# A cross-attention and FP4 feed-forward layer: every engine's order written anew, and Silu in place of tanh and a gating operation from the third unit on

## The chip, the cores and the metric

The kernel runs on the 8 cores of one Trainium2 chip, each with 4 of the 32 batches. Nothing is exchanged between cores. The metric is the device time of one execution in microseconds, that of the slowest core. Engine names are those of the profile: PE (TensorE), DVE (VectorE), ACT (ScalarE), POOL (GpSimd), SP (SyncE, which issues all transfers).

## The reference

For each batch, x has 100 rows of 256 and ctx 361 rows of 256. With 16 heads of 16:

```python
x = x + relu(softmax(layernorm(x) @ ctx^T per head + mask) @ ctx -> heads joined @ wo_w.T + wo_b)
g = fp4_linear(layernorm(x), w_gate)        # 704 wide
y = fp4_linear(layernorm(x), w_up)
x = x + fp4_linear(silu(g) * y, w_down)
```

`fp4_linear` first rounds both of its operands: each block of 16 values is divided by its scale (largest magnitude over 6), rounded to the grid 0, 0.5, 1, 1.5, 2, 3, 4, 6, and multiplied by the scale again. Everything is float32.

## The kernel before, in words

**Attention.** A batch b goes through PE as 16 `max_scores(b, h)` (a 100x361 product whose row maximum DVE takes with `read_max(b, h)`, two banks of PSUM in turn), then 12 `scores(b, n)` (a 128x400 transposed product with the negated maxima as an extra row, two banks), each followed by `exponentials(b, n)` on ACT, then three `attend(b, kt)`, `sum_rows(b)`, `turn_reciprocals(b)`, `normalize_att(b)` on DVE and `project(b)`; `middle(b)` on DVE gives the new x and its moments. The products are in float16: keys and queries are split into a high and a low part, cast on ACT (`high_keys`, `high_queries`), subtracted on POOL (`low_keys`, `low_queries`), and SP copies the keys' parts into `key_stack` with four or eight small transfers per call of `stack_keys(b, part)`. `stack_max(b)` copies the negated maxima into the extra row.

**Weights.** Each of w_gate, w_up and w_down (i = 0, 1, 2; 768, 768 and 704 KB) is loaded by SP, then goes through `w_maxima` (DVE), `w_invert` (DVE), `w_ratio` (POOL), `w_abs` (ACT), `w_round` and `w_grid` (DVE), `w_dequantize` (POOL), and four `turn_weights(i, n)` (PE), copied by `w_copy(i, n)` (ACT).

**Feed-forward.** A batch's normalized x takes the like path (`f_deviations` on POOL, `normalize_x` on ACT, `maxima`, `invert`, `take_ratio`, `magic`, `round_of`, `grid_of`, `dequantize`, `turn_x`, `copy_x`). The 704 columns are done in two halves of 352; a half of a batch is a unit u, eight in all. Unit u is `gate_product(u)`, `up_product(u)` on PE; `take_tanh(u)` on ACT, tanh(g/2) out of PSUM; `gated(u)` on DVE, (tanh + 1) * g; `value_h(u)`, 0.5 times that times `up`; the rounding path; `turn_h(u)`, `copy_h(u)` and half of `down(b)`; `result(b)` adds x and `store(b)` sends it off.

**Order.** Each engine runs a list of these calls written out by hand and waits on semaphores inside each, so an instruction that waits holds up all behind it on its engine. PE shares banks of PSUM between uses: a call's `after=(...)` names the copy that has to be over first. `fill(n)` issues n idle products into a spare bank. A flag read from the mask picks between a version without and one with mask; the inputs take the one without.

`normalize_x`, `take_tanh`, `gated`, `value_h` and the lists are what the change and the steps below speak of.

Of the kernel before, what the change touches and what calls it, by code (L numbers as in the profile page):

```python
# [15 lines left out]
H = 16  # L16
# [44 lines left out]
PROBS = 6  # L61

# [6 lines left out]
def xattn_ffn(nc, x, keys_3, keys_t, values, mask, wo_t_in, w_gate, w_up, w_down, out):  # L69
    stack = ExitStack()  # L70
    with stack:
# [63 lines left out]
        def wide_tiles(what, over):  # L135
# [33 lines left out]
            gate_ready up_ready tanh_ready h_gated part_summed y_ready stored""".split()  # L169
# [48 lines left out]
        def _(sp):  # L218
# [92 lines left out]
        def _(pool):  # L311
# [86 lines left out]
            low_queries(0)  # L398
            low_key_stacks(1)
            low_keys(1)  # L400
            q_deviations(1)
# [3 lines left out]
            w_ratio(0)  # L405
            low_queries(3)
            w_scale_of(0)
# [12 lines left out]
            w_dequantize(2)  # L420
            take_ratio("x", 1)
            scale_of("x", 1)
            scale_of("h", 0)
            take_ratio("h", 0)
            scale_of("h", 1)
            dequantize("x", 1)
            take_ratio("h", 1)
            f_deviations(2)
            dequantize("h", 0)
            scale_of("x", 2)  # L430
            take_ratio("x", 2)
            dequantize("h", 1)
            take_ratio("h", 2)
            dequantize("x", 2)
            scale_of("h", 2)
            f_deviations(3)
            take_ratio("h", 3)
            scale_of("h", 3)
            scale_of("x", 3)
            take_ratio("x", 3)  # L440
            dequantize("h", 2)
            scale_of("h", 4)
            take_ratio("h", 4)
            take_ratio("h", 5)
            dequantize("x", 3)
            scale_of("h", 5)
            dequantize("h", 3)
            dequantize("h", 4)
            dequantize("h", 5)
            take_ratio("h", 6)  # L450
            scale_of("h", 6)
# [6 lines left out]
        def _(act):  # L458
# [108 lines left out]
            normalize_queries(0)  # L567
            high_queries(0)
            sum_mask()
            mask_queries(0, 0)  # L570
            high_key_stacks(0)
# [3 lines left out]
            high_keys(2)  # L575
# [3 lines left out]
            high_queries(2)  # L579
            normalize_queries(3)  # L580
            mask_queries(1, 0)
            turned_max(0)
            mask_queries(1, 1)
            high_queries(3)
            mask_queries(2, 0)
            w_abs(0)
            mask_queries(2, 1)
            for n in range(0, 12):
                exponentials(0, n)
            mask_queries(3, 0)  # L590
            w_copy(0, 0)
            copy_att(0)
            mask_queries(3, 1)
            w_copy(0, 1)
            high_keys(3)
            turned_max(1)
            w_copy(0, 2)
            w_copy(0, 3)
            w_abs(1)
            for n in range(0, 6):  # L600
                exponentials(1, n)
            normalize_x(0)
            for n in range(6, 10):
                exponentials(1, n)
            turned_max(2)
            for n in range(10, 12):
                exponentials(1, n)
            copy_att(1)
            w_copy(1, 0)
            for n in range(0, 2):  # L610
                exponentials(2, n)
            w_copy(1, 1)
            for n in range(2, 4):
                exponentials(2, n)
            w_copy(1, 2)
            exponentials(2, 4)
            magic("x", 0)
            for n in range(5, 7):
                exponentials(2, n)
            w_copy(1, 3)  # L620
            for n in range(7, 9):
                exponentials(2, n)
            w_abs(2)
            exponentials(2, 9)
            copy_x(0)
            for n in range(10, 12):
# [8 lines left out]
            for n in range(4, 6):  # L635
                exponentials(3, n)
            magic("x", 1)
            for n in range(6, 9):
                exponentials(3, n)
            magic("h", 0)  # L640
            for n in range(9, 12):
                exponentials(3, n)
            copy_x(1)
            w_copy(2, 0)
            magic("h", 1)
            copy_att(3)
            normalize_x(2)
            take_tanh(2)
            magic("x", 2)
            take_tanh(3)  # L650
            magic("h", 2)
            copy_x(2)
            w_copy(2, 1)
            normalize_x(3)
            take_tanh(4)
            w_copy(2, 2)
            magic("h", 3)
            take_tanh(5)
            w_copy(2, 3)
            magic("x", 3)  # L660
            copy_h(0)
            copy_h(1)
            magic("h", 4)
            magic("h", 5)
            copy_h(2)
            copy_x(3)
            take_tanh(6)
            take_tanh(7)
# [9 lines left out]
        def _(dve):  # L678
# [99 lines left out]
            def value_h(u):  # L778
                dve.wait_ge(s["h_gated"], u + 1)
# [645 lines left out]
```

## Time and profile before

| | |
|---|---|
| median of 3 runs | 133.92 us (133.82 to 134.12) |
| profiled execution | 135.25 us, span 133.4 us on core 1, the slowest |
| spans of the cores 0 to 7 | 126.7, 133.4, 125.1, 129.4, 128.6, 126.3, 131.1, 126.0 us |
| busy on core 1 | PE 115.5 us, DVE 93.0, ACT 68.2, POOL 59.4 |

The span runs from the first to the last instruction of a core. The profiled execution's time is 1.85 us more than its span. PE's busy share counts pipelined products, so it is not PE at its peak; the granted clock says at which of its two levels PE ran.

### The profile page before, as it was taken

What the parts mean: (1) busy time and instruction counts of PE and PEld (TensorE: products, weight loads), DVE (VectorE), ACT (ScalarE), POOL (GpSimd) and SP (SyncE); (2) the same over time, 40 slices, a digit from 0 to 9 for tenths busy, and PEclk for the clock granted to TensorE, in tenths of its full rate; (3) what the DMA queues carried; (4) which work ended last, traced back from release to release, by engine and by line L of the source; (5) the groups of instructions that cost most, each with busy time, mean ns of one, the idle gap of its engine ahead of it and who ended that gap; (6) DMA issues with size and microseconds to landing.
All of it is one profiled execution on the core that took longest, in us unless ns stands there. A gap on an engine that the chain in (4) does not pass through costs nothing.

```text
span 133.4 us, 2790 instructions; the slowest of 8 cores (125.1 to 133.4 us)
## 1 busy us (share of the span) xinstructions
PE 115.5 (87%) x1040; PEld 72.5 (54%) x1040; DVE 93.0 (70%) x198; ACT 68.2 (51%) x139; POOL 59.4 (45%) x87
## 2 busy tenths in 40 slices
PE   5983799898891999994999999599999999799891
PEld 2541333344571766653686767257766556457670
DVE  4005889999837766795898878856578887776611
ACT  0594836588773534267495864255823563324120
POOL 3320398491340860069127335534365565457500
PEclk9999559999999655899999999869999999999999
DMA  3899984234297012260000000000000000100111
GB/s 57 229 230 247 376 270 103 70 74 137 73 283 296 0 29 70 63 227 1 5 0 0 5 1 2 5 0 0 5 0 0 0 0 7 31 2 0 31 36 36
DMA packets 5667, 10.01 MB, mean 75 GB/s; under 512 B 1024, under 2 KB 3852, under 8 KB 5652
## 3 DMA queue, kind: packets, MB, share of 16 engines
q1 hardware_dynamic: 5652, 9.80, 25.9%
q8 instruction: 10, 0.16, 0.5%
q14 instruction: 5, 0.04, 0.1%
HBM read 7.69 MB, written 0.41 MB: 61 GB/s over the span
## 4 chain that ended last, share of the span: by engine, by line
PE 55%; SPq 14%; DMA 13%; DVE 6%; issue 4%; ACT 3%; POOL 2%; POOLq 0%
PE psum L1044 16%; SPq L259 11%; PE psum L1078 8%; DMA key<-in_keys 8%; PE psum L1013 6%; DMA w_raw<-in_w_up 5%; PE psum L1096 5%; PE psum L1035 5%; PE psum L1119 4%; PE psum L986 3%; PE psum L1003 2%; PE psum L993 2%; DVE x_inv L733 2%; POOL f_shift L331 2%; PE psum L955 1%
## 5 line engine op out<-in xcount | busy, mean ns | idle before, releaser
L704 DVE TENSOR_REDUCE neg_max<-psum 100x1 f32<-100x361 f32 x64 | 31.9, 525 | 5.4 <-PE psum L1096 4.0
L518 ACT ACTIVATE probs<-psum 128x400 f32<-128x400 f32 (+1 forms) x48 | 22.0, 502 | 14.0 <-PE psum L1119 13.6
L955 PE MATMUL psum<-ones 128*128 128x361 f16 x87 | 25.9, 391 | 2.2 <-POOL minus_one L317 1.4
L1096 PE MATMUL psum<-key_stack,query_stack 96*100 96x361 f16 x64 | 23.6, 389 | 3.4 <-DVE neg_max L704 2.9
L1044 PE MATMUL psum<-wgu,x_t 128*100 128x352 f32 x64 | 22.9, 493 | 2.1 <-DVE w_raw L776 1.5
L1119 PE MATMUL psum<-query_stack,key_stack 97*128 97x200 f16 (+1 forms) x96 | 15.1, 261 | 2.3 <-ACT probs L518 1.9
L1096 PEld LDWEIGHTS psum<-key_stack,query_stack 96*100 96x100 f16 x64 | 8.4, 139 | 13.5 <-DVE neg_max L704 11.2
L1044 PEld LDWEIGHTS psum<-wgu,x_t 128*100 128x100 f32 x64 | 10.4, 176 | 8.9 <-issue 3.1
L955 PEld LDWEIGHTS psum<-ones 128*128 128x128 f16 x87 | 10.5, 123 | 7.1 <-issue 2.5
L1119 PEld LDWEIGHTS psum<-query_stack,key_stack 97*128 97x128 f16 (+1 forms) x96 | 8.4, 112 | 8.3 <-ACT probs L518 4.8
L370 POOL TENSOR_TENSOR w_raw<-w_g,w_scale 128x1536 f32<-128x1536 f32 (+1 forms) x3 | 8.2, 2735 | 8.8 <-DVE w_g L751 8.7
L1078 PE MATMUL psum<-wd,key 128*100 128x256 f32 (+1 forms) x48 | 11.3, 383 | 0.8 <-ACT key L560 0.5
L1035 PE MATMUL psum<-probs,val_ones 128*17 128x100 f32 (+1 forms) x384 | 10.6, 250 | 0.3 <-ACT probs L518 0.3
L504 ACT ACTIVATE query_stack<-psum,head_mask 96x400 f16<-96x400 f32 x16 | 8.5, 583 | 3.1 <-PE psum L970 2.9
L393 POOL TENSOR_TENSOR w_g<-w_g,h_scale 100x352 f32<-100x352 f32 x8 | 6.6, 835 | 6.6 <-DVE w_g L762 6.6
L1078 PEld LDWEIGHTS psum<-wd,key 128*100 128x100 f32 (+1 forms) x48 | 7.7, 166 | 3.4 <-ACT key L560 0.9
L1035 PEld LDWEIGHTS psum<-probs,val_ones 128*17 128x17 f32 (+1 forms) x384 | 7.8, 97 | 2.8 <-ACT probs L518 1.7
L360 POOL TENSOR_TENSOR w_raw<-w_raw,w_inv 128x1536 f32<-128x1536 f32 (+1 forms) x3 | 8.2, 2733 | 2.5 <-DVE w_inv L735 2.5
L384 POOL TENSOR_TENSOR w_raw<-w_raw,h_inv 100x352 f32<-100x352 f32 x8 | 6.7, 835 | 3.6 <-DVE h_inv L735 3.5
L1013 PE MATMUL psum<-wo_t,att_raw 128*100 128x256 f32 x32 | 8.2, 401 | 0.0
L554 ACT ACTIVATE w_g<-psum 100x352 f32<-100x352 f32 x8 | 3.7, 464 | 8.7 <-PE psum L1044 8.7
L680 DVE BATCH_NORM_STATS2 q_stats<-x_in 100x6 f32<-100x256 f32 x4 | 1.7, 414 | 8.3 <-DMA x_in<-in_x 8.3
(91 smaller groups left out, 181.3 us busy)
## 6 DMA issues: line engine op xcount, KB each, us to landing
val_ones<-in_values SPq DMA_DIRECT2D x4, 408.0 KB, 8.4
key<-in_keys SPq DMA_DIRECT2D x2, 541.5 KB, 8.9
key_t<-in_keys_t SPq DMA_DIRECT2D x3, 361.0 KB, 10.4
key_stack<-k_hi SPq DMA_DIRECT2D x24, 45.1 KB, 2.0
w_raw<-in_w_gate SPq DMA_DIRECT2D x1, 768.0 KB, 12.0
w_raw<-in_w_up SPq DMA_DIRECT2D x1, 768.0 KB, 7.3
w_raw<-in_w_down SPq DMA_DIRECT2D x1, 704.0 KB, 4.1
mask_t<-in_mask SPq DMA_DIRECT2D x1, 541.5 KB
```

Source lines behind the costliest of these rows:

```text
L259: sp.dma_start(dst, src[PAIR * j:PAIR * (j + 1), :, :]).then_inc(k_stacked[b][part], 16)
L360: nc.gpsimd.tensor_tensor(by_block(w_raw[i][:, :]), by_block(w_raw[i][:, :]), per_block(w_inv[i][:, :], P, w_n[i]), ALU.mult).then_inc(s[" ...
L504: nc.scalar.activation(query_stack[0:ROWS3, b % STACKS, k * JS:(k + 1) * JS, c, :], q_turn.rearrange("p (a q) -> p a q", a=JS), ACT.Copy, ...
L518: nc.scalar.activation(probs[(KT * b + kt) % PROBS][0:rows, j, :, :].rearrange("p g q -> p (g q)"), psum[0:rows, SCORE + n % SCORE_BANKS, ...
L704: nc.vector.tensor_reduce(neg_max[b % 2][:, h:h + 1], psum[0:S, MAXB + (H * b + h) % MAX_BANKS, 0:L], AX.X, ALU.max, negate=True).then_inc ...
L955: nc.tensor.matmul(psum[:, SPARE, 0:L], ones[:, 0:P], ones[:, 0:L], start=True, stop=True)
L1013: last = nc.tensor.matmul(proj_bank, att[b][:, g, :], wo_t[:, g, :], start=(g == 0), stop=(g == GS - 1))
L1035: last = nc.tensor.matmul(att_bank[PAIR * j:PAIR * j + VW, g * S:(g + 1) * S], val_ones[b][0:rows, kt, h * VW:(h + 1) * VW], probs[(KT * b ...
L1044: last = nc.tensor.matmul(dst[u], x_t[b % slots["x"]][:, k, :], wgu[:, k, cols], start=(k == 0), stop=(k == HALVES - 1))
L1078: last = nc.tensor.matmul(down_bank[b], h_t[u % slots["h"]][0:rows, k, :], wd[0:rows, part * PT + k, :], start=(part == 0 and k == 0), sto ...
L1096: last = nc.tensor.matmul(dst, query_stack[0:SPLIT_ROWS, b % STACKS, a, c, :], key_stack[0:SPLIT_ROWS, b % STACKS, a, :], start=True, stop ...
L1119: last = nc.tensor.matmul(dst, key_stack[0:used, b % STACKS, a, n0:n0 + rows], query_stack[0:used, b % STACKS, a, :, :].rearrange("p c q - ...
```

## The change

The lists of all five engines are put in another order. The amount of work is the same, but for one idle product less (50 for 51 in the branch that runs), and for the units from the third on: there ACT computes Silu itself, `gated` is dropped, and `value_h` multiplies by 1.0 in place of 0.5.

```diff
+TANH_UNITS = 2
...
+            def take_silu(u):
+                act.wait_ge(s["gate_ready"], u + 1)
+                if u >= slots["h"]:
+                    act.wait_ge(s["h_gridded"], u - slots["h"] + 1)
+                nc.scalar.activation(silu[u % slots["h"]][:, :], gate[u], ACT.Silu).then_inc(s["silu_ready"], 1)
...
             def value_h(u):
-                dve.wait_ge(s["h_gated"], u + 1)
+                if u < TANH_UNITS:
+                    dve.wait_ge(s["h_gated"], u + 1)
+                else:
+                    dve.wait_ge(s["silu_ready"], u - TANH_UNITS + 1)
...
-                nc.vector.scalar_tensor_tensor(val["h"][i][:, :], silu[i][:, :], 0.5, up[u], ALU.mult, ALU.mult).then_inc(s["h_valued"], 1)
+                nc.vector.scalar_tensor_tensor(val["h"][i][:, :], silu[i][:, :], 0.5 if u < TANH_UNITS else 1.0, up[u], ALU.mult, ALU.mult).then_inc(s["h_valued"], 1)
```

PE's wait "gate" is on `silu_ready` for those units. SP's list:

```diff
             load_keys(1)
-            load_values(3)
             load_weight(0)
             load_keys(2)
-            load_projection()
             stack_ones()
+            load_values(2)
+            load_values(1)
+            load_values(3)
             stack_keys(1, 0)
             stack_keys(1, 1)
             stack_keys(2, 0)
             stack_max(0)
-            load_values(0)
+            load_keys(3)
             stack_keys(2, 1)
             load_weight(1)
-            load_keys(3)
-            load_values(2)
-            load_values(1)
+            load_values(0)
+            load_projection()
+            stack_keys(3, 1)
             stack_max(1)
             stack_keys(3, 0)
-            stack_keys(3, 1)
+            stack_max(2)
             load_weight(2)
-            stack_max(2)
             stack_max(3)
```

POOL's list, first half:

```diff
+            low_keys(3)
+            w_ratio(1)
             w_scale_of(1)
-            w_ratio(1)
-            low_keys(3)
+            w_dequantize(1)
             f_deviations(0)
-            w_dequantize(1)
+            take_ratio("x", 0)
             scale_of("x", 0)
-            take_ratio("x", 0)
-            w_scale_of(2)
-            w_ratio(2)
             dequantize("x", 0)
             f_deviations(1)
-            w_dequantize(2)
+            w_ratio(2)
+            w_scale_of(2)
             take_ratio("x", 1)
             scale_of("x", 1)
+            dequantize("x", 1)
+            w_dequantize(2)
```

ACT's list, from the second batch on: `normalize_x(0)` stands after all twelve `exponentials(1, n)` and `w_copy(1, 0)`, no longer after the sixth; `high_keys(3)` after `exponentials(0, 1)`, no longer after all of batch 0's and two `w_copy`; and from the end of batch 2's exponentials:

```diff
             turned_max(3)
-            normalize_x(1)
+            w_abs(2)
             take_tanh(0)
+            magic("x", 1)
             copy_att(2)
-            for n in range(0, 4):
+            for n in range(0, 8):
                 exponentials(3, n)
```

DVE's list: `w_round(0)` and `w_grid(0)` come after `read_max(1, 4)` and `read_max(1, 5)`, before it was after `read_max(1, 9)` and `read_max(1, 10)`; `w_maxima(1)` after `read_max(2, 0)`, before it was after `read_max(1, 14)`; and from the last maxima on:

```diff
+            maxima("x", 1)
             turned_max16(3)
+            invert("x", 1)
             w_round(2)
-            maxima("x", 1)
+            round_of("x", 1)
+            reciprocal_sums(2)
+            grid_of("x", 1)
             w_grid(2)
-            reciprocal_sums(2)
-            invert("x", 1)
             gated(0)
+            normalize_att(2)
             value_h(0)
-            normalize_att(2)
```

PE's list: `scores(0, n)` begin after `max_scores(1, 7)` (before: after `max_scores(1, 11)`) and are spread between maxima of batches 1 and 2; the three `attend(0, kt)` follow all of them; `gate_product(1)` comes after `scores(3, 7)` and `attend(3, 0)`, before it came after `scores(3, 3)`.

## Rows read from the trace of the kernel before

**Rows 1.** The page: span, then PE's busy tenths and its granted clock in 40 slices.
```profile
span 133.4 us, 2790 instructions; the slowest of 8 cores (125.1 to 133.4 us)
...
PE   5983799898891999994999999599999999799891
...
PEclk9999559999999655899999999869999999999999
```
**Rows 2.** Timeline of PE, core 1: start, us, engine, line, operation, out and in, [idle before, releaser].
```profile
43.16 0.36 PE L1096 MATMUL psum<-key_stack,query_stack 96*100 96x361 f16 x1 [2.68 <-DVE neg_max L704]
...
61.88 0.38 PE L1119 MATMUL psum<-query_stack,key_stack 97*105 97x200 f16 x2 [1.70 <-ACT probs L518]
...
85.11 2.35 PE L1044 MATMUL psum<-wgu,x_t 128*100 128x352 f32 x4 [1.49 <-DVE w_raw L776]
...
95.79 1.43 PE L1044 MATMUL psum<-wgu,x_t 128*100 128x352 f32 x4
```
**Rows 3.** The same timeline of PE, core 5.
```profile
54.77 0.38 PE L1119 MATMUL psum<-query_stack,key_stack 97*105 97x200 f16 x2 [1.70 <-ACT probs L518]
...
78.00 2.64 PE L1044 MATMUL psum<-wgu,x_t 128*100 128x352 f32 x4 [1.49 <-DVE w_raw L776]
...
88.64 1.43 PE L1044 MATMUL psum<-wgu,x_t 128*100 128x352 f32 x4
```
**Rows 4.** The same timeline of PE, core 2.
```profile
78.60 1.40 PE L1044 MATMUL psum<-wgu,x_t 128*100 128x352 f32 x4 [1.49 <-DVE w_raw L776]
...
87.59 1.43 PE L1044 MATMUL psum<-wgu,x_t 128*100 128x352 f32 x4
```
**Rows 5.** Timeline of DVE, core 1: `w_maxima(1)`, the first half of `invert("x", 1)`.
```profile
40.91 1.75 DVE L728 TENSOR_REDUCE w_scale<-w_raw 128x96 f32<-128x1536 f32 x1 [3.11 <-DMA w_raw<-in_w_up]
...
82.14 2.16 DVE L733 TENSOR_SCALAR x_inv<-x_scale 100x16 f32<-100x16 f32 x1
```
**Rows 6.** Timeline of DVE, core 5: `w_maxima(1)`.
```profile
37.38 1.75 DVE L728 TENSOR_REDUCE w_scale<-w_raw 128x96 f32<-128x1536 f32 x1
```
**Rows 7.** Timeline of SP's queue, core 1: start of issue, us of issue, line, what.
```profile
29.35 1.62 SPq L229 DMA_DIRECT2D val_ones<-in_values  x1
...
33.56 0.57 SPq L232 DMA_DIRECT2D w_raw<-in_w_up  x1
34.17 0.43 SPq L226 DMA_DIRECT2D key_t<-in_keys_t  x1
34.64 2.38 SPq L229 DMA_DIRECT2D val_ones<-in_values  x2
```
**Rows 8.** The page's transfers: what, queue, count, KB each, median us to landing.
```profile
val_ones<-in_values SPq DMA_DIRECT2D x4, 408.0 KB, 8.4
...
w_raw<-in_w_up SPq DMA_DIRECT2D x1, 768.0 KB, 7.3
```
**Rows 9.** Timeline of POOL, core 1.
```profile
57.92 0.19 POOL L326 TENSOR_TENSOR f_shift<-f_moment,minus_one 100x1 f32<-100x1 f32 x1
...
58.77 2.04 POOL L331 TENSOR_TENSOR f_shift<-f_shift,f_rstd 100x1 f32<-100x1 f32 x1
...
81.68 2.59 POOL L370 TENSOR_TENSOR w_raw<-w_g,w_scale 128x1408 f32<-128x1408 f32 x1 [3.65 <-DVE w_g L751]
```
**Rows 10.** Groups by form, core 1: ... count | busy us, mean ns | idle before.
```profile
L529 ACT ACTIVATE w_g<-w_raw 128x1408 f32<-128x1408 f32 x1 | 1.4, 1378 | 0.0
...
L704 DVE TENSOR_REDUCE neg_max<-psum 100x1 f32<-100x361 f32 x64 | 31.9, 525 | 5.4 <-PE psum L1096 4.0
...
L776 DVE SCALAR_TENSOR_TENSOR w_raw<-w_g,psum 100x352 f32<-100x352 f32 x8 | 4.0, 497 | 2.8 <-ACT w_g L554 2.6
...
L751 DVE SCALAR_TENSOR_TENSOR w_g<-w_g,w_raw 128x1408 f32<-128x1408 f32 x1 | 1.6, 1603 | 0.0
```
**Rows 11.** Timeline of ACT, core 1: the table load, and the operation after unit 2's tanh.
```profile
4.77 1.28 ACT L480 ACT_TABLE_LOAD   x1 [4.77 <-POOL q_shift L331]
...
99.77 0.42 ACT L541 ACTIVATE x_grid<-x_ratio 100x256 f32<-100x256 f32 x1 [2.05 <-POOL x_ratio L384]
```

More of the change, by code:

```diff
@@ L610, in _ @@
-            for n in range(0, 2):
-                exponentials(2, n)
             w_copy(1, 1)
-            for n in range(2, 4):
+            exponentials(2, 0)
+            magic("x", 0)
+            for n in range(1, 8):
                 exponentials(2, n)
             w_copy(1, 2)
[L616 to L619, printed above, removed]
+            exponentials(2, 8)
+            copy_x(0)
+            normalize_x(1)
@@ L620, in _ @@
             w_copy(1, 3)
[L621 to L626, printed above, removed]
+            for n in range(9, 12):
                 exponentials(2, n)
             turned_max(3)
-            normalize_x(1)
+            w_abs(2)
             take_tanh(0)
+            magic("x", 1)
             copy_att(2)
-            for n in range(0, 4):
+            for n in range(0, 8):
@@ L1194, in attend_and_feed @@
+                turn_weights(0, 0)
+                max_scores(1, 14)
+                for n in range(6, 8):
+                    scores(0, n)
+                max_scores(1, 15)
+                turn_weights(0, 1, after=("weights", 0))
+                max_scores(2, 0)
+                scores(0, 8)
+                max_scores(2, 1)
+                scores(0, 9)
+                turn_weights(0, 2, after=("weights", 1))
+                max_scores(2, 2)
+                for n in range(10, 12):
                     scores(0, n)
@@ L1245, in attend_and_feed @@
                 scores(1, 4)
-                fill(1)
-                scores(1, 5)
-                max_scores(2, 15)
-                attend(1, 0)
-                scores(1, 6)
-                turn_max(2, after=("maxima", 1))
-                scores(1, 7)
-                fill(2)
-                scores(1, 8)
-                fill(1)
-                scores(1, 9)
-                for h in range(0, 2):
+                max_scores(2, 13)
+                attend(1, 0)
+                max_scores(2, 14)
@@ L1258, in attend_and_feed @@
+                for n in range(5, 7):
+                    scores(1, n)
+                fill(2)
+                scores(1, 7)
+                max_scores(2, 15)
+                scores(1, 8)
+                max_scores(3, 0)
+                attend(1, 1)
+                for n in range(9, 11):
+                    scores(1, n)
+                turn_max(2, after=("queries", 7))
+                for h in range(1, 3):
                     max_scores(3, h)
-                attend(1, 1)
-                scores(1, 10)
@@ L1283, in attend_and_feed @@
+                turn_x(0, after=("maxima", 2))
+                scores(2, 8)
+                for h in range(12, 14):
                     max_scores(3, h)
-                turn_reciprocals(1, after=("weights", 6))
-                for n in range(5, 7):
+                attend(2, 1)
+                turn_weights(1, 3, after=("weights", 6))
+                for n in range(9, 11):
                     scores(2, n)
-                max_scores(3, 12)
-                turn_weights(1, 3, after=("reciprocals", 1))
@@ L1289, in attend_and_feed @@
-                scores(2, 7)
-                max_scores(3, 13)
-                scores(2, 8)
-                max_scores(3, 14)
-                project(1, after=("weights", 7))
-                scores(2, 9)
-                max_scores(3, 15)
-                attend(2, 1)
-                turn_x(0, after=("maxima", 2))
-                for n in range(10, 12):
-                    scores(2, n)
+                for h in range(14, 16):
+                    max_scores(3, h)
+                scores(2, 11)
```

387 lines of the change are left out of this document (183 added, 204 removed).

## The prediction

> **What bounds the kernel now.** I read the page first: its line on the span, the share of PE by slices, and the granted clock by slices [rows 1]. The reader is to see that PE is nearly full from slice 5 on, with two dents, and that the clock is at its lower level (1.2 of 2.4 GHz) around 13 to 20 us, 43 to 53 us and 84 to 87 us. So the questions are what made the dents, and what the low clock behind them cost.
>
> The timeline of PE answers the first. On core 1, the slowest, four places matter [rows 2]: at 43.16 a maxima product after 2.68 us of idle, released by DVE; at 61.88 `scores(1, 8)` after 1.70, released by an exponential; at 85.11 `gate_product(1)` after 1.49, released by `gated(0)` on DVE; at 95.79 `gate_product(2)`, from where to the end of the span (37.6 us) no gap is over 0.41. The same timeline of core 5 [rows 3] has the second and the third gap, with the same 1.70 and 1.49, 23.23 us apart as on core 1 (85.11 less 61.88, 78.00 less 54.77), but not the first. All eight cores show those two. Core 2 [rows 4] has the 1.49 gap too, but its clock did not fall behind it.
>
> The timeline of DVE gives the cause of the first gap [rows 5]: `w_maxima(1)` waited 3.11 us, until 40.91, for the transfer of `w_up`, and with it all maxima behind it on DVE. On core 5 it started at 37.38 without a wait [rows 6]. SyncE's queue shows why it came late: `w_up` is issued at 33.56, behind four `stack_keys` and `load_values(0)`, and two more values transfers follow at 34.64 [rows 7]; it landed 7.3 us after its issue [rows 8]. So the slow core is bound by a transfer there, then by PE at half clock; between 60 and 77 us by DVE's maxima in turn with PE; from 95.79 on by PE alone.
>
> The second gap is POOL's doing: `f_shift` for the first batch took 2.04 us where a product of its size takes 0.19, and ACT stood in `normalize_x(0)` for it with exponentials behind. POOL's other row is `w_dequantize(2)`, 81.68 to 84.27 [rows 9]. In just that time DVE's `invert("x", 1)`, an operation of 16 columns, took 2.16 us, and `gated(0)` stood behind it [rows 5]. That is the third gap.
>
> **The change part by part**, for core 1, against the profiled execution's own 135.25 us (its span 133.4 and 1.85 around it). The median of the runs shown is 133.92, 0.990 of that, and I scale by it at the end.
>
> (a) *The transfer of `w_up`.* In SyncE's new order `load_keys(3)` (0.43 us of issue) stands ahead of it in place of `load_values(0)` (1.62), so it is issued 1.2 us earlier [rows 7]; two more maxima, 2 x 0.5 us [rows 10], stand before `w_maxima(1)` on DVE, which otherwise has had the same work by then. Behind it in the queue now come 408 and 512 KB, not 361 and 816. Of the 3.11 us wait 2.2 go by these two, 0.9 may stay: -2.2. Both ends: 0 (the transfers share, and it lands no earlier against its need) and -3.1.
>
> (b) *The half clock behind it.* From the start of `w_maxima(1)` to `scores(1, 8)` core 1 took 20.97 us (40.91 to 61.88), core 5 17.39 (37.38 to 54.77), same work, full clock. With the gap shut: -3.6; if 0.9 us of wait still drops the clock, 0.
>
> (c) *`normalize_x(0)`* moves on ACT from the middle of batch 1's exponentials to behind them, and on POOL `w_dequantize(1)` goes ahead of `f_deviations(0)`. The 1.70 gap goes; DVE had maxima to do at 0.5 us each, and PE had run ahead of it, so the ends are 0 and -1.7; PE is released for the maxima too, so I take -1.7. Late next is `copy_x(0)`, which `gate_product(0)` needs only after the last maximum.
>
> (d) *`gated(0)`.* `invert("x", 1)` now stands before `w_round(2)`, so before `w_dequantize(2)` can begin, and `gated(0)` follows `w_grid(2)` directly: -1.5 (ends 0 and -1.5).
>
> (e) *The clock behind it.* `gate_product(1)` to `gate_product(2)`: 10.68 us on core 1, 10.64 on core 5 (78.00 to 88.64), 8.99 on core 2, where it stayed up [rows 2, 3, 4]: -1.7 (ends 0 and -1.7).
>
> (f) *Start.* One more `query_moments` (0.6 us) before `low_key_stacks(0)`, less the flag's 0.3 us, now earlier: first maximum +0.3. The half clock of 13 to 20 us stays, as PE still waits there for keys.
>
> (g) *New waits.* `load_values(0)` now goes behind `w_up`. Values land 8.4 us (median) after issue [rows 8]; issued at about 32.9, that is 41.3. PE stands at `attend(0, 0)` at about 39.6, but DVE has `w_maxima(1)`, two maxima and `w_invert(1)` to do meanwhile, which cover it to about 40.6: 0 to 3, I take 0.4. Second, `w_abs(2)` now stands on ACT ahead of `take_tanh(0)` and all of batch 3's exponentials. It waits for `w_ratio(2)`. From `w_invert(2)` to the end of `gated(0)` are 2.6 (POOL, as the like product in [rows 9]), 1.4 (ACT), 1.6, 1.6 [rows 10], x's pieces and `gated` itself, about 8.9 us; PE has in that time four maxima, `gate_product(0)`, `up_product(0)`, two `attend`, eight `scores` and the two sums, about 9.2. A margin of 0.3: 0 to 2, I take 0.6. Together +1.0.
>
> (h) *A clock fall somewhere else.* Each core had one or two; a new order makes gaps whose place I can't see. Half of (b)'s and a bit: +1.9 (ends 0 and 3.6).
>
> (i) *Silu.* Six `gated` go, 6 x 0.497 = 3.0 us of DVE [rows 10], and six tanh become six Silu of the same shape. All of it lies after 95.79, where PE has no gap to give back: 0. In the last unit, `value_h(7)` waits for `up_product(7)` either way. One table load is added, 1.28 us as at the start [rows 11]; in the old trace it was run only after the wait was over, so it stands between `gate_product(2)` and Silu. ACT idles 2.05 us soon after the old tanh of that unit [rows 11], and `value_h(2)` needs `up_product(2)`, 1.9 us later than the gate, so 0; without that cover +1.3.
>
> The Trainium skill says (SBUF — State Buffer, section "Who interferes with whom") that a DVE instruction with two SBUF inputs, or in a two-port mode, and a GpSimd instruction that reads SBUF exclude each other for a whole instruction. By that rule, the trace agrees: both long operations end with their neighbour. By the rule `dequantize("x", 1)` and `w_grid(2)` can shut each other out again, and one 1.6 us more would come at `gate_product(1)`; the sum above has 0.6 there.
>
> Sum: -2.2 - 3.6 - 1.7 - 1.5 - 1.7 + 0.3 + 1.0 + 1.9 = -7.5, so 127.75; times 0.990: **126.5 us**.
>
> **Rivals.** *The transfer is late as before (B).* (a) and (b) are not had, and (h) is this very fall: 127.75 + 2.2 + 3.6 - 1.9 = 131.65, scaled 130.4. For it: the slowest core decides, cores 1 and 5 differed by 3.5 us at `w_maxima(1)`, and more values (1.2 MB) are loaded early. Against: the earlier issue.
> *The gap at `gate_product(1)` stays (C)*, behind `w_abs(2)` and DVE's chain, with its clock: + 1.5 + 1.7, less (h): 129.05, scaled 127.8.
> *Table reloads (D), the slower side.* If Silu's table lacks Abs, each `magic` between two Silu reloads it: ten loads, nine more than I count. In the tail ACT and PE hand over in turn; nine times 1.28 on that path is 11.5, scaled 137.9. It decides for slower from the sixth that is not hidden (7.5 over 1.28). The trace shows Identity, Abs, Copy, Exp and Tanh under one load, which speaks for filler functions in common. The Trainium skill (ScalarE: Activation LUTs, section "Table sets: the hidden batching unit") has copy, identity and abs in every set; by that rule one load.
> *The order does nothing for the slowest core*: the gaps close and others open of the same size, 133.9.
>
> **How the numbers follow.** Forecast 0.58 (123.0 to 129.0), B 0.18, C 0.12, D 0.06, no net gain or a new stall that outweighs it 0.06. The low end has every end in our favour: -10.7 + 0.3, scaled 123.6, and 0.6 for a denser tail. The high end reaches B with 1 us more: 131.5. A change of 0.2% (0.27 us) is about what a measurement here can tell. Faster: forecast, B, C less a tenth for what I haven't seen, 0.84; same 0.05; slower 0.11.
>
> **What would show it.** DVE's wait ahead of `w_maxima(1)` under 1 us on every core; clock full from 20 us on in most cores; no 1.70 gap at `scores(1, 8)`; `gate_product(1)` without a gap; exactly two table loads, the second before the first Silu, with `value_h(2)` not late for it; 37 to 38 us from `gate_product(2)` to the end. Cores closer together than 125.1 to 133.4. Wrong: a wait on values at `attend(0, 0)`, ACT idle ahead of `w_abs(2)` with PE idle behind, or more than two loads.

## The result, and the profile after

The changed kernel takes 124.02 us (median of 4 runs, 123.07 to 124.80), the kernel before 134.02 in the same set: ratio 0.926, with an interval of 0.915 to 0.938. The forecast was 126.5, in a range of 123.6 to 131.5, so the result lies inside, near the low end. Some executions of every kernel here are some per cent longer, with one die's cores at a lower clock; ratios leave them out, medians and ranges do not. The profiled execution took 123.07 us, of which 121.2 is the span of core 0, the slowest. The eight spans lie from 119.2 to 121.2 us; before they lay from 125.1 to 133.4.

The page of the changed kernel, core 0, answers to [rows 1]. In the PE line the two dents are gone, and the granted clock is at its lower level in one place alone, its sixth slice, 15 to 18 us (12 to 21 us over all cores).

```profile
span 121.2 us, 2779 instructions; the slowest of 8 cores (119.2 to 121.2 us)
...
PE   5946399989789799999999899999999997898990
...
PEclk9999959999999999999999999999999999999999
```

PE's timeline on core 0 answers to [rows 2]. The columns are start, length, engine and line, operation, tiles, and in brackets the idle time before it with its releaser. The reader is to see that `attend(0, 0)` waited 0.77 us, and that `gate_product(0)`, `(1)` and `(2)`, at 69.63, 77.08 and 84.34, have no gap ahead of them.

```profile
40.79 1.57 PE L1041 MATMUL psum<-probs,val_ones 128*17 128x100 f32 x64 [0.77 <-ACT probs L519]
...
69.63 1.40 PE L1050 MATMUL psum<-wgu,x_t 128*100 128x352 f32 x4
...
77.08 1.35 PE L1050 MATMUL psum<-wgu,x_t 128*100 128x352 f32 x4
...
84.34 1.35 PE L1050 MATMUL psum<-wgu,x_t 128*100 128x352 f32 x4
```

The profile puts the 0.77 us down to an exponential, but `attend(0, 0)` needs only batch 0's first four, over before 37.5, and `load_values(0)`. SyncE issued that transfer at 34.40 and it landed 6.3 us later, at 40.7; PE started at 40.79. So this wait is one for values. It is there on cores 0, 2, 4 and 6 (0.52 to 0.77 us), each time ended within 0.1 us of the landing; on the other four the values landed 5.0 to 5.5 us after issue, before PE came. The row is that transfer's own, from a view of the time around its issue.

```profile
val_ones<-in_values SPq DMA_DIRECT2D x1, 408.0 KB, 6.3
```

DVE's timeline on core 0 answers to [rows 5]. `w_maxima(1)` still waits for `w_up`, but 0.56 us in place of 3.11 (0 on cores 1, 3, 5 and 7, at most 0.56). The inverse of x takes 0.15 us in place of 2.16. The new chain has one wait of its own: `w_round(2)` stood 1.21 us for `w_abs(2)`, and PE had work meanwhile. `gated(0)` follows `w_grid(2)` at 76.19, in time for PE.

```profile
39.70 1.75 DVE L732 TENSOR_REDUCE w_scale<-w_raw 128x96 f32<-128x1536 f32 x1 [0.56 <-DMA w_raw<-in_w_up]
...
70.00 0.15 DVE L737 TENSOR_SCALAR x_inv<-x_scale 100x16 f32<-100x16 f32 x1
...
71.65 1.62 DVE L751 SCALAR_TENSOR_TENSOR w_raw<-w_g,w_raw 128x1408 f32<-128x1408 f32 x1 [1.21 <-ACT w_g L530]
...
74.66 1.61 DVE L755 SCALAR_TENSOR_TENSOR w_g<-w_g,w_raw 128x1408 f32<-128x1408 f32 x1
76.19 0.51 DVE L780 SCALAR_TENSOR_TENSOR w_raw<-w_g,psum 100x352 f32<-100x352 f32 x1
...
87.68 0.52 DVE L791 SCALAR_TENSOR_TENSOR w_raw<-w_raw,psum 100x352 f32<-100x352 f32 x1 [0.39 <-PE psum L1050]
```

POOL's timeline on core 0 answers to [rows 9]: `f_shift` is back to 0.19 us, and the long operation has changed places. `dequantize("x", 1)` took 1.92 us where its like took 0.62 at 63.98; it began beside DVE's `w_grid(2)` (74.66 to 76.27) and ended after it.

```profile
56.37 0.19 POOL L332 TENSOR_TENSOR f_shift<-f_shift,f_rstd 100x1 f32<-100x1 f32 x1
...
63.98 0.62 POOL L394 TENSOR_TENSOR x_deq<-x_grid,x_scale 100x256 f32<-100x256 f32 x1 [3.64 <-DVE x_grid L766]
...
74.83 1.92 POOL L394 TENSOR_TENSOR x_deq<-x_grid,x_scale 100x256 f32<-100x256 f32 x1 [3.33 <-DVE x_grid L766]
76.72 2.59 POOL L371 TENSOR_TENSOR w_raw<-w_g,w_scale 128x1408 f32<-128x1408 f32 x1
```

SyncE's queue on core 0 answers to [rows 7]: `w_up` is issued at 33.77, before it was 33.56 on core 1. Over the eight cores it is issued at 31.94 to 33.77, before at 31.95 to 33.62: at the same time.

```profile
24.06 5.83 SPq L260 DMA_DIRECT2D key_stack<-k_hi  x8
...
30.57 0.58 SPq L227 DMA_DIRECT2D key_t<-in_keys_t  x1
31.19 2.54 SPq L260 DMA_DIRECT2D key_stack<-k_lo  x4
33.77 0.59 SPq L233 DMA_DIRECT2D w_raw<-in_w_up  x1
34.40 0.43 SPq L230 DMA_DIRECT2D val_ones<-in_values  x1
```

ACT's groups by shape and its timeline on core 0 answer to [rows 11]. There is one table load beside that of the start; Silu takes 464 ns, the two tanh that are left 450. The load began at 85.39 without a wait, while `gate_product(2)` (84.34 to 85.69) was still running, and Silu began at 86.68, right behind it. `value_h(2)`, at 87.68 in DVE's rows, waited 0.39 us for `up_product(2)` on PE, so the load held up nothing behind Silu.

```profile
L561 ACT ACTIVATE w_raw<-psum 100x352 f32<-100x352 f32 x6 | 2.8, 464 | 5.5 <-PE psum L1050 5.4
...
L561 ACT ACT_TABLE_LOAD x1 | 1.3, 1283 | 0.0
...
L555 ACT ACTIVATE w_g<-psum 100x352 f32<-100x352 f32 x2 | 0.9, 450 | 0.5 <-PE psum L1050 0.5
```

```profile
85.39 1.28 ACT L561 ACT_TABLE_LOAD   x1
86.68 0.46 ACT L561 ACTIVATE w_raw<-psum 100x352 f32<-100x352 f32 x1
```

### The profile page after: what moved, and what is told of

It is laid out like the page before. It is cut to its first block, busy times and chain, and to the rows that moved or that the text cites. A ratio compares the mean times of both kernels' runs of the same rounds, so it can differ in the third digit from the quotient of the medians.

```text
span 121.2 us, 2779 instructions; the slowest of 8 cores (119.2 to 121.2 us)
## 1 busy us (share of the span) xinstructions
PE 106.9 (88%) x1039; PEld 68.3 (56%) x1039; DVE 87.3 (72%) x192; ACT 68.8 (57%) x140; POOL 60.2 (50%) x87
## 4 chain that ended last, share of the span: by engine, by line
PE 69%; DVE 14%; DMA 7%; ACT 4%; issue 2%; SPq 2%
PE psum L1050 16%; PE psum L1102 10%; PE psum L1084 9%; PE psum L1041 8%; DMA x_in<-in_x 7%; PE psum L1125 6%; PE psum L1019 6%; DVE neg_max L708 6%; PE psum L992 4%; PE psum L1009 3%; PE psum L961 3%; ACT probs L519 2%; PE psum L999 2%; DVE w_g L755 1%; DVE w_raw L751 1%
## 5 line engine op out<-in xcount | busy, mean ns | idle before, releaser
L708 DVE TENSOR_REDUCE neg_max<-psum 100x1 f32<-100x361 f32 x64 | 31.4, 522 | 3.5 <-PE psum L1102 3.0
L1102 PE MATMUL psum<-key_stack,query_stack 96*100 96x361 f16 x64 | 21.2, 352 | 2.6 <-DVE neg_max L708 1.4
L961 PE MATMUL psum<-ones 128*128 128x361 f16 x86 | 20.9, 355 | 2.1 <-POOL minus_one L318 1.4
L1050 PE MATMUL psum<-wgu,x_t 128*100 128x352 f32 x64 | 21.4, 465 | 0.4 <-ACT x_t L548 0.4
L1125 PE MATMUL psum<-query_stack,key_stack 97*128 97x200 f16 (+1 forms) x96 | 14.0, 252 | 0.3
L1102 PEld LDWEIGHTS psum<-key_stack,query_stack 96*100 96x100 f16 x64 | 7.6, 125 | 11.8 <-DVE neg_max L708 8.0
L961 PEld LDWEIGHTS psum<-ones 128*128 128x128 f16 x86 | 9.6, 115 | 6.3 <-issue 1.7
L1050 PEld LDWEIGHTS psum<-wgu,x_t 128*100 128x100 f32 x64 | 9.8, 167 | 5.9 <-ACT x_t L548 0.6
L394 POOL TENSOR_TENSOR x_deq<-x_grid,x_scale 100x256 f32<-100x256 f32 x4 | 3.8, 946 | 8.8 <-DVE x_grid L766 8.7
L992 PE MATMUL psum<-ident,w_raw 128*128 128x128 f32 (+2 forms) x36 | 6.5, 279 | 0.3 <-ACT key L567 0.2
```

What stands on the lines that cost most here:

```text
L394: nc.gpsimd.tensor_tensor(by_block(deq[k][i][:, :]), by_block(grid[k][i][:, :]), per_block(scale[k][i][:, :], S, widths[k]), ALU.mult).the ...
L708: nc.vector.tensor_reduce(neg_max[b % 2][:, h:h + 1], psum[0:S, MAXB + (H * b + h) % MAX_BANKS, 0:L], AX.X, ALU.max, negate=True).then_inc ...
L961: nc.tensor.matmul(psum[:, SPARE, 0:L], ones[:, 0:P], ones[:, 0:L], start=True, stop=True)
L992: last = nc.tensor.transpose(turn_bank(rows, BANK)[:, col:col + cols], src, ident[0:cols, 0:cols])
L1050: last = nc.tensor.matmul(dst[u], x_t[b % slots["x"]][:, k, :], wgu[:, k, cols], start=(k == 0), stop=(k == HALVES - 1))
L1102: last = nc.tensor.matmul(dst, query_stack[0:SPLIT_ROWS, b % STACKS, a, c, :], key_stack[0:SPLIT_ROWS, b % STACKS, a, :], start=True, stop ...
```

## The experiments

Theory 1 is that of the prediction: waits of DVE and ACT opened gaps on PE, each cost its own length and the granted clock behind it, and the order gains by shutting them; Silu gives nothing. The rivals are that Silu gives part of it, that one edit alone gives it, or that the gain has another source. All ratios are against the kernel before, run on the same chip in the same set.

### The changed kernel again

> The changed kernel once more, as the yardstick for the others of this set: 124.0 us. Both theories: the clock is at its upper level on every core from 20 us on, and gate_product(2) to the end takes 36.9 us.

No edit. 124.51 us against 134.12: 0.935 (0.919 to 0.951), spans 119.4 to 122.0 us. The gain stands. With the first set, the changed kernel lies between 0.926 and 0.935, and versions that differ by less than about 1% aren't told apart here.

### The new order with tanh in every unit

```diff
-TANH_UNITS = 2
+TANH_UNITS = 8
...
-            take_silu(2)
+            take_tanh(2)
...
+            gated(2)
             value_h(2)
```

(the last two for all units from the third on)

> The new order with tanh and gated for all eight units. Theory 1 (the whole gain is the order: gaps shut and the clock kept up; from gate_product(2) on PE sets the pace and DVE's six operations lie beside it): within 0.4 us of the changed kernel, gate_product(2) to the end 36.9 to 37.2 us. Theory 2 (Silu gives the 0.75 us by which that stretch became shorter, since DVE's chain was just in time there): 0.7 to 1.0 us slower than the changed kernel, and that stretch back at 37.6. Theory 3 (the 3.0 us of DVE were on the path): up to 3 us slower.

123.74 us: 0.930 (0.920 to 0.940), the same as the changed kernel in that set. DVE has the eight `gated` again, its busy time on the page is 90.1 us in place of 87.3, and `gate_product(2)` to the end is 36.9 us (85.30 to 122.2 on core 2), as with Silu. The first tanh of the tail starts 1.38 us after `gate_product(2)` (86.68 and 85.30), the Silu of the changed kernel 2.34 us after it: the table load costs Silu 0.96 us, which the wait for `up_product(2)` covers. So the whole gain is that of the order.

The groups of DVE and PE's timeline, core 2:

```profile
L780 DVE SCALAR_TENSOR_TENSOR w_raw<-w_g,psum 100x352 f32<-100x352 f32 x8 | 4.0, 501 | 1.0 <-ACT w_g L555 1.0
```

```profile
85.30 1.35 PE L1056 MATMUL psum<-wgu,x_t 128*100 128x352 f32 x4
```

### The old order with Silu from the third unit on

```diff
-            take_tanh(2)
+            take_silu(2)
...
-            gated(2)
             value_h(2)
```

(for units 2 to 7, with the new `value_h`)

> The old order with Silu from the third unit on. Theory 1: 134.0 us, no change, with one table load more, hidden. Theory 2: 133.2, with gate_product(2) to the end at 36.9. Theory 3: 131 to 132. If the table load is not hidden: 135.3.

134.93 us (133.03 to 136.18) against 134.12; no interval can be given, but it isn't faster. `gate_product(2)` to the end is 37.6 us (95.08 to 132.7 on core 3), as before. All gaps of the old order are there: on core 3 a wait of 1.56 us for `w_up`, the inverse of 2.16 us, the 1.49 us ahead of `gate_product(1)`. The load again lies right ahead of the first Silu and costs nothing.

DVE's, PE's and ACT's timelines, core 3:

```profile
40.19 1.75 DVE L735 TENSOR_REDUCE w_scale<-w_raw 128x96 f32<-128x1536 f32 x1 [1.56 <-DMA w_raw<-in_w_up]
...
81.44 2.16 DVE L740 TENSOR_SCALAR x_inv<-x_scale 100x16 f32<-100x16 f32 x1
```

```profile
84.41 2.14 PE L1048 MATMUL psum<-wgu,x_t 128*100 128x352 f32 x4 [1.49 <-DVE w_raw L783]
...
95.08 1.43 PE L1048 MATMUL psum<-wgu,x_t 128*100 128x352 f32 x4
```

```profile
96.23 1.28 ACT L561 ACT_TABLE_LOAD   x1
97.52 0.46 ACT L561 ACTIVATE w_raw<-psum 100x352 f32<-100x352 f32 x1
```

### The new order with `w_up` late

```diff
-            load_weight(1)
             load_values(0)
             load_projection()
+            load_weight(1)
```

> The new order with load_weight(1) issued behind load_values(0) and load_projection() (1.0 us of issue and 920 KB later). Theory 1 (a wait for w_up costs itself and the half clock behind it): DVE waits 2 to 3.5 us ahead of w_maxima(1), PE idles over 2 us, its clock falls for some 10 us behind it, and the time is 128 to 131. Rival (the wait costs only itself): 126 to 127. Rival (DVE's later work takes it up): 124 to 125.

130.46 us: 0.978 (0.950 to 1.006). Three lines of SyncE's list alone take back about 6 us of the gain. `w_up` is issued at 35.44 on core 4, behind 408 and 512 KB, and lands 7.6 us later. What it costs is seen core by core (the third column from the start of `w_maxima(1)` to `gate_product(0)`):

| core | DVE's wait | PE's gap | to `gate_product(0)` |
|---|---|---|---|
| 7 | 1.01 | under 1 | 29.88 |
| 1 | 2.15 | 1.71 | 29.82 |
| 5 | 3.03 | 2.59 | 32.62 |
| 6 | 3.03 | 2.60 | 34.07 |
| 3 | 3.16 | 2.73 | 32.93 |
| 2 | 3.23 | 2.80 | 32.57 |
| 0 | 3.80 | 3.36 | 34.15 |
| 4 | 4.21 | 3.78 | 34.08 |

In the changed kernel that stretch is 29.84 to 30.14 us on all cores. A wait that PE feels as 1.71 us cost only itself; six from 2.59 us on cost themselves and 2.7 to 4.3 us more behind them, at the lower clock. Theory 1 stands. The waits made here (1.01 to 4.21 us) are longer than those of the kernel before (0 to 3.11), so the 6 us are not the size of terms (a) and (b); those came to about 6 us on the slowest core alone.

DVE's and PE's timelines of core 4, PE's granted clock on it, and the two rows on core 1:

```profile
43.01 1.75 DVE L732 TENSOR_REDUCE w_scale<-w_raw 128x96 f32<-128x1536 f32 x1 [4.21 <-DMA w_raw<-in_w_up]
```

```profile
45.26 0.80 PE L1102 MATMUL psum<-key_stack,query_stack 96*100 96x361 f16 x2 [3.78 <-DVE neg_max L708]
```

```profile
PEclk9999859999999965579999999999999999999998
```

```profile
43.19 0.80 PE L1102 MATMUL psum<-key_stack,query_stack 96*100 96x361 f16 x2 [1.71 <-DVE neg_max L708]
```

### The old order with `w_up` early

```diff
+            load_weight(1)
             load_values(0)
             stack_keys(2, 1)
-            load_weight(1)
```

> The old order with load_weight(1) issued ahead of load_values(0) and stack_keys(2, 1), some 4 us earlier. Theory 1 (the slowest core is the one that waits longest for w_up, and whose clock falls behind it): no wait ahead of w_maxima(1) on any core, no half clock between 43 and 55 us, spans of the cores within 3 us of each other at 125 to 128, time 128 to 129.5. Rival (other transfers set the slowest core): no change, 134; or attend(0, 0) then waits for values, and 132 to 134.

135.73 us: 1.012 (1.006 to 1.018), about 1% slower. Theory 1's 128 to 129.5 missed; its second rival, a wait for values, is what came. DVE's wait for `w_up` is gone on all cores, as meant, but on all eight PE waits 2.36 to 4.23 us at `attend(0, 0)` for the values, which now come behind `w_up` (on core 3 issued at 30.45 and landed 7.6 us later, PE starts at 38.10), and the clock is at its lower level behind that. On core 3 PE stood there from 33.87; in the changed kernel it comes to its `attend(0, 0)` at about 40.0. Because the new order puts other work ahead of `attend(0, 0)`, PE waits there for the same transfer at most 0.77 us. SyncE's edit alone moves the wait to another engine.

PE's and DVE's timelines, core 3 (`issue` is a wait for which the profile shows no releaser):

```profile
38.10 1.54 PE L1035 MATMUL psum<-probs,val_ones 128*17 128x100 f32 x32 [4.23 <-issue]
```

```profile
42.03 1.74 DVE L728 TENSOR_REDUCE w_scale<-w_raw 128x96 f32<-128x1536 f32 x1
```

### The old order with `normalize_x(0)` late

```diff
-            normalize_x(0)
...
             exponentials(1, n)
+            normalize_x(0)
             copy_att(1)
...
-            maxima("x", 0)
...
+            maxima("x", 0)
             w_maxima(2)
```

(the first on ACT, the second on DVE, where it passes four maxima)

> The old order with normalize_x(0) on ACT behind all twelve exponentials of batch 1, and maxima(x, 0) on DVE behind four more maxima. Theory 1 (the 1.70 us gap at scores(1, 8) costs its length): the gap is gone, 132.3. Rival (DVE's maxima set the pace there and the gap is slack): 133.5 to 134. Rival (x's path gets late for gate_product(0)): 134 or more.

130.30 us (128.25 to 131.24) against 133.13, no interval; some 2.8 us less by the medians for a gap of 1.70, a rough figure, and more than the 132.3 expected. The 1.70 us is gone on all cores. The 1.49 us ahead of `gate_product(1)` is still there, yet on six of the eight cores the clock stays up behind it: from `gate_product(1)` to `(2)` 8.99 us on core 4, where before it was 10.6 to 12.0 on all but core 2. That is the likeliest source of what was gained beyond the 1.70.

PE's timeline, core 4:

```profile
76.57 1.40 PE L1044 MATMUL psum<-wgu,x_t 128*100 128x352 f32 x4 [1.49 <-DVE w_raw L776]
...
85.56 1.43 PE L1044 MATMUL psum<-wgu,x_t 128*100 128x352 f32 x4
```

### The old order with `invert("x", 1)` early

```diff
+            invert("x", 1)
             w_grid(2)
             reciprocal_sums(2)
-            invert("x", 1)
```

> The old order with invert(x, 1) ahead of w_grid(2) on DVE in place of behind it, so that it no longer stands beside w_dequantize(2) of POOL. Theory 1 (the two shut each other out, and this makes the 1.49 us gap at gate_product(1) and the fall of the clock behind it): invert takes 0.2 us and not 2.16, the gap shrinks to under 0.3 us, gate_product(1) to gate_product(2) takes 9.0 us on all cores, and the time is 130.5 to 131.5. Rival (w_dequantize(2) only meets another operation of DVE): gap of 1 us or more stays, 133 to 134.

131.63 us: 0.990 (0.977 to 1.003), about 1.3 us less, not clear of noise in the time of the slowest core. The profile is clearer. The inverse takes 0.17 us on every core, the 1.49 us gap is gone, `gate_product(0)` to `(1)` is 5.72 us in place of 7.37 (77.74 to 85.11 in [rows 2]), and `(1)` to `(2)` is 8.95 on all cores. It shows up to 3.4 us less in that stretch; the time of the slowest core gains less of it, since the wait for `w_up` (0 to 3.38 us by core) and the 1.70 us gap still decide which core is last, spans 121.4 to 129.6.

DVE's and PE's timelines, core 3:

```profile
71.41 0.17 DVE L733 TENSOR_SCALAR x_inv<-x_scale 100x16 f32<-100x16 f32 x1
```

```profile
69.11 1.40 PE L1044 MATMUL psum<-wgu,x_t 128*100 128x352 f32 x4
...
74.83 1.35 PE L1044 MATMUL psum<-wgu,x_t 128*100 128x352 f32 x4
...
83.77 1.43 PE L1044 MATMUL psum<-wgu,x_t 128*100 128x352 f32 x4
```

### These three moves together

The last three edits in one kernel.

> The three moves together in the old order, nothing else. Theory 1 (these three places are nearly all of the gain): 124.5 to 126.0. Rival (most of the gain is in the rest of the new order, which keeps PE dense everywhere, and the clock falls in other places here): 127.5 to 130.

129.79 us: 0.980 (0.972 to 0.988). Theory 1's 124.5 to 126.0 missed. One gap is left, that of the values at `attend(0, 0)`, 2.1 to 4.3 us, and the clock falls behind it; the waits for `w_up`, the 1.70 and the 1.49 us are gone. So the move on SyncE's queue was the wrong part, not the other two.

PE's timeline, core 7:

```profile
38.84 1.54 PE L1035 MATMUL psum<-probs,val_ones 128*17 128x100 f32 x32 [3.46 <-issue]
```

### Four moves on the old order

Of the four values transfers the one that `attend(0, 0)` needs goes early in place of the last, and `w_up` passes the other; the moves on ACT and DVE as above.

```diff
-            load_values(3)
+            load_values(0)
...
             stack_max(0)
-            load_values(0)
-            stack_keys(2, 1)
             load_weight(1)
+            load_values(3)
+            stack_keys(2, 1)
```

> The old order with four moves: values(0) among the early transfers in place of values(3), w_up issued directly behind stack_max(0), normalize_x(0) behind batch 1's exponentials, invert(x, 1) ahead of w_grid(2). Theory 1 (the early w_up was slow only because values(0) then came late; with both in time the old order has no gap over 1 us left and its clock stays up): spans of 120 to 123 us, time 124 to 125.5, as good as the whole new order or within 1 us. Rival (the rest of the new order gives 2 us or more by itself): 126.5 to 129.

125.89 us against 134.02: 0.939 (0.932 to 0.946), 0.4 us over theory 1's range and below its rival's. The profiled execution took 124.32 us, spans 119.9 to 122.3, no gap over 1.2 us on PE from 20 us on, one short fall of the clock (core 7, at about 30 us), and `w_maxima(1)` without a wait. Its interval overlaps those of the changed kernel. So four moves give at least most of the gain of five lists written anew, and this version is also the test of the three terms (a) with (b), (c), and (d) with (e) together. `gate_product(2)` to the end is 37.5 us (84.82 to 122.3), as in the old order, 0.6 more than in the new one; that much is the rest of the new order's.

DVE's timeline and the clock of core 4, the slowest:

```profile
36.82 1.74 DVE L728 TENSOR_REDUCE w_scale<-w_raw 128x96 f32<-128x1536 f32 x1
```

```profile
PEclk9999558999999999999999999999999999999999
```

### The new order without idle products in the branch

```diff
-                fill(1)
...
-                fill(8)
```

(all 50 idle products of the branch that runs)

> The new order without the 50 idle products of the attention part (nothing of the computation is left out). Theory 1 (they hold the clock at its upper level while PE waits for DVE): the clock is at its lower level in parts of 20 to 55 us, and the time is 2 to 6 us longer, 126 to 130. Rival (PE is busy enough without them): 124 or a little less, 123.5, as products no longer stand behind them.

127.81 us: 0.954 (0.945 to 0.964), against 0.926 and 0.935 for the changed kernel in other sets: some 3 us slower. On all eight cores the clock falls at 14 to 16 us and is at its lower level until 39 to 46 us; spans 122.1 to 125.9. On core 0 `gate_product(0)` starts at 70.45, 0.8 us later than with the idle products, on core 5 at 74.13. Removing 50 products gains nothing where they lie (PE waited there) and costs the clock.

The page of core 0, and the start of its attention part in PE's timeline; the maxima products take the time of the lower level, and DVE still sets part of their pace:

```profile
PEclk9999955555556999999999999999999999999999
```

```profile
18.86 0.54 PE L1102 MATMUL psum<-key_stack,query_stack 96*100 96x361 f16 x1 [1.56 <-DVE neg_max L708]
```

### Two attempts to go past the changed kernel

The first takes the last wait for `w_up` away: `load_values(0)` and `(3)` change places, and `w_up` goes ahead of `stack_keys(2, 1)`.

```diff
-            load_values(3)
+            load_values(0)
...
-            stack_keys(2, 1)
             load_weight(1)
-            load_values(0)
+            stack_keys(2, 1)
+            load_values(3)
```

> The new order with values(0) early in place of values(3), and w_up issued ahead of stack_keys(2, 1), 2.5 us sooner. Theory 1 (what is left of the wait for w_up, 0 to 0.6 us, is on the path of DVE): 0 to 0.6 us less than the changed kernel, 123.7 to 124.2, and no wait of DVE on a transfer after 20 us. Rival (the later stack_keys(2, 1) makes max_scores(2, 0) wait): 124.5 to 126.

125.14 us: 0.933 (0.928 to 0.939), no gain. The time is in the rival's range, but mostly not by its reason. DVE doesn't wait; the wait has moved again: ACT stands up to 2.06 us for the transfer of `load_keys(3)`, issued 0.6 us ahead of `w_up`, with exponentials behind it, and PE waits up to 1.42 us at about 36 us for one of them. ACT's timeline, core 0:

```profile
35.05 0.79 ACT L474 CAST k_hi<-key_t 128x722 f16<-128x722 f32 x1 [2.06 <-DMA key_t<-in_keys_t]
```

The second is that kernel with more idle products ahead of the attention part.

```diff
-            fill(7)
+            fill(11)
...
-            fill(5)
+            fill(9)
...
-                fill(1)
+                fill(5)
                 for h in range(0, 2):
```

> The same, and twelve more idle products in PE's waits before the first maximum (4 ahead of turn_mask, 4 ahead of the second turn_queries, 4 ahead of max_scores(0, 0)). Theory 1 (the half clock of 13 to 20 us follows PE's waits of 0.7 to 1.8 us there): the clock stays up from the start on most cores, the first five maxima take 0.5 and not 0.58 us, 0.4 to 0.8 us less, 123.0 to 123.7. Rival (the clock falls there anyway, or the idle products push the first maximum out by 0.6 us or more): no change or up to 1 us slower.

127.01 us: 0.935 (0.925 to 0.945), no gain either, though in its profiled execution the clock is full over the whole span on six of eight cores (mean 1.000). On those six cores `w_maxima(1)` starts at 37.30 to 39.74, in the changed kernel at 37.65 to 39.70 over all eight, so the clock at 12 to 21 us gives nothing back by then. That DVE's maxima and the transfers pace that stretch is the likeliest reason; it wasn't tested by itself. Of the other two cores one has the gap of the version before (1.25 us), the other 1.42 us at a maxima product of batch 2, whose keys are stacked behind `w_up`. The changed kernel and its twin with tanh stay the best that was measured, with this one and the four moves inside the noise of them.

## Why the prediction was right or wrong

Against the profiled executions (135.25 to 123.07 us, spans 133.4 on core 1 to 121.2 on core 0) the change gave -12.2 us where the sum had -7.5. By stretches:

| stretch | before | after | measured | forecast |
|---|---|---|---|---|
| DVE's wait for `w_up`, (a) | 3.11 | 0.56 | -2.55 | -2.2 |
| start, (f): DVE ready for `w_maxima(1)` at 37.80, then 39.14, less two maxima (1.0) | | | +0.3 | +0.3 |
| from there to `gate_product(0)`, (b), (c), values of (g) | 36.83 | 29.93 and two maxima | -5.9 | -4.9 |
| `gate_product(0)` to `(2)`, (d), (e), `w_abs(2)` of (g) | 18.05 | 14.71 | -3.3 | -2.6 |
| `gate_product(2)` to the end, (i) | 37.61 | 36.86 | -0.75 | 0 |
| a clock fall elsewhere, (h) | | none | 0 | +1.9 |

**The term that failed is (h).** "A new order makes gaps whose place I can't see" was put at +1.9, and from 21 us on no core has such a fall; the largest gap of PE on core 0 from there on is 0.77 us. The error was to take the number of falls of the old kernel as a property of it: each had a wait with a name, the diff removed all three, and the waits that the new lists could bring had been counted already in (g). Counted once they'd have given 125.85, scaled 124.6. (h) is 1.9 of the 4.7 us by which the sum missed the profiled execution; the other 2.8 are 0.35 in (a), 1.0 in the third row (0.4 of it the values term of (g), the rest not traced), 0.7 in the fourth (nearly all `w_abs(2)`) and the tail.

**(a) was right in size and wrong in half of its mechanism.** `w_up` was to be issued 1.2 us earlier. Over the cores it is issued at the same time as before, and on the slowest 0.2 us later. The 1.62 us of issue that was to be saved belonged to core 1 alone; on the other seven cores the old `load_values(0)` took 0.57 to 0.59 us. What holds is the other half: DVE comes to `w_maxima(1)` later (at 37.65 to 39.17, before at 35.32 to 38.58; 1.5 us later in the mean, 1.0 of it the two maxima). The landing took 5.9 us on core 0 and 7.3 on core 1 before [rows 8], but in the kernel before it took 4.4 to 7.3 us by core with one and the same order, and in the changed one 4.4 to 6.4. So that the new queue made it land sooner is not shown; core 1 was the worst of eight. In the late version, with 408 and 512 KB directly ahead, it took 6.9 to 8.1 us on all cores.

**(b) and (c)** hold: the late version shows a wait there and the clock behind it, and the late `normalize_x(0)` shuts the 1.70 us. They may not be additive with (e), as the sum had them: in the profiled execution without the 1.70 the clock stayed up behind the 1.49 on six of eight cores, before on one. The fall behind the first gap lasted longer than the prediction read, to about 55 us and not 53.

**(d) and (e)** hold to 0.15 us: 5.72 for 7.37 and 8.95 for 10.68 in the version with that move alone. Of their rival C, the gap that stays behind `w_abs(2)`, only DVE's wait of 1.21 us came; PE had work.

**(g)** was counted +1.0 and came to 0 in time, but not for want of the wait. The values landed at 40.7 where 41.3 was forecast, PE came at about 40.0 where 39.6 was, and waited 0.77 us. That the prediction names as a sign of being wrong, and it came, in a harmless size: from `w_maxima(1)` to `gate_product(0)` the cores with the wait (0, 2, 4, 6) took 29.91 to 29.98 us and those without it 29.84 to 30.14 us. DVE's `w_maxima(1)`, 39.70 to 41.45, lay beside it, as the prediction had it. Under the old order, with values behind `w_up` too, PE stood 2.4 to 4.2 us and the clock fell.

**(i)** holds in its price: two table loads in all, 3 us of DVE's work gone without effect, shown by both swaps of tanh and Silu. Its step that the load runs only after the wait for `gate_product(2)` failed: it began 0.3 us before the product was over, and Silu came 0.96 us late, not 1.28. Rival D is out: Abs and Identity stand between the Silu and bring no reload. The Trainium skill (ScalarE: Activation LUTs, section "Table sets: the hidden batching unit") has them in every set; the trace agrees, with its one load of 1.28 us beside that of the start.

**The port.** The long operation moved to `dequantize("x", 1)`, 1.92 us for 0.62. The Trainium skill (SBUF — State Buffer, section "Who interferes with whom") has a DVE instruction with two SBUF inputs and a GpSimd instruction that reads SBUF shut each other out; the trace agrees, as POOL's operation ended only after DVE's 1.61 us. It was on no path: `w_dequantize(2)` behind it was over at 79.31, and PE came to `turn_weights(2, 0)` at 81.87.

**The scale.** The factor 0.990 belonged to one profiled execution, above the median of its kernel. The changed kernel's profiled execution was its fastest, 124.02 is 1.008 of it. The sum's error of 4.7 us against the profiled execution shrank to 2.5 against the median by this alone, which is luck. The range's low end was also drawn with less than every end in favour, as it took (a) at 2.2 and not at its end of 3.1; with that it would be 122.7.

**Not foreseen** is the tail of 0.75 us. It belongs to the order, since the tail is 36.9 us in the new order with tanh too and 37.5 or more in all versions of the old. About 0.3 us of it is `turn_weights(2, 1)`, which stood behind `gate_product(2)` and now stands ahead (84.08 to 84.34 on core 0), so it is moved and not saved; the rest wasn't traced. The forecast of 37 to 38 us for this stretch was over the measured 36.9.

## What to carry to other kernels

Give each gap of the bounding engine a name (which instruction waited, for whom, and what held that one), and price it with the clock behind it: here three gaps of 2.68, 1.70 and 1.49 us took 5.9 us themselves and, by terms (b) and (e), about 5 more behind them. Moving a transfer ahead of another one is two edits: find when the passed one is needed, or the wait only changes its engine (1.012 in place of a gain). Don't take the releaser that a profile names on trust where several things are awaited: the wait at `attend(0, 0)` stands there as one for an exponential, and ended with the landing of the values. And read a transfer on all cores before pricing its place in the queue: the spread over the cores of one kernel was as large as what was to be explained. When a diff rewrites every list, find the few moves that shut the named gaps; four of them gave 0.939 of 0.926 to 0.935.

## What the runs showed of the hardware

- The same gap costs the clock or not. A 1.49 us gap of PE at the same place was followed by the lower level on seven cores and not on the eighth before, and on two cores and not on six once an earlier gap of 1.70 was gone. In the late version one of 1.71 us passed without a fall and six from 2.59 us all brought one, but in versions of the old order falls also followed gaps of 1.22 and 1.29 us. What decides between them stays open.
- At the lower level from about 15 to 39 or 46 us the kernel without idle products lost only about 3 us; the same level for 8 to 11 us behind a gap that ended at 43 to 46 us cost 2.7 to 4.3 us.
- A table load of 1.28 us began without a wait of its own, 0.3 us before the product that its Silu needs was over, and made Silu 0.96 us later than tanh in its place.
- The same eight small transfers of `stack_keys(2, 0)` took SyncE 4.98 to 6.23 us to issue by core in one execution of the kernel before (5.36 to 6.02 after), and the same 768 KB landed 4.4 to 7.3 us after issue, so the time of a landing isn't had to within 1 us by adding up calls.
